# A fused two-layer perceiver kernel: context loaded first, rope sine in one wait, folds and second queries as fillers in other slots, sums joined on VectorE, other order in stage c

### Which function is being tuned?

```python
x = x + _L0_xattn_ref(_layernorm(x), ctx_512, ...)  # a: causal attention on 64 keys
x = x + _L0_attn_ref(_layernorm(x), ...)            # b: gated projection
x = x + _L0_ffn_ref(_layernorm(x), ...)             # c: 8 routed experts and two low-rank adapters
x = x + _L1_xattn_ref(_layernorm(x), ctx_512, ...)  # d: attention on 6272 context rows, 16 heads
x = x + _L1_attn_ref(_layernorm(x), ...)            # e: causal attention on 64 rows
x = x + _L1_ffn_ref(_layernorm(x), ...)             # f: 32 routed experts

def _L1_xattn_ref(hidden_q, kv_c, Wq, w_kc_q, w_kc_kv, W_qr, W_kr, Wo):   # stage d
    q_hk = (hidden_q @ Wq.T).reshape(Bv, Sv, H, K)
    q_big = jnp.einsum('bshk,hkq->bshq', q_hk, w_kc_q)
    q_big = _apply_rope(q_big, sin_q[None, :, None, :], cos_q[None, :, None, :])
    kv_r = _apply_rope(kv_c, sin_k[None], cos_k[None])
    q_r = jnp.einsum('bshq,hqr->bhsr', q_big, W_qr)
    k_r = jnp.einsum('bld,hdr->bhlr', kv_r, W_kr)
    scores = jnp.einsum('bshr,bhlr->bhsl', q_r, k_r)
    attn = jax.nn.softmax(scores, axis=-1)
    ctx_c = jnp.einsum('bhsl,bld->bhsd', attn, kv_r)
    ctx_lat = jnp.einsum('bhsd,hkd->bhsk', ctx_c, w_kc_kv)
    ctx = ctx_lat.transpose(0, 2, 1, 3).reshape(Bv, Sv, H * K)
    return ctx @ Wo.T
```

### What does the change do?

1. Loads: the context and the rope tables are issued ahead of the small vectors and `a_wo`; SP waits for both before it issues the expert weights of stage c.
2. Stage a: the work on `dt` goes behind the softmax. Stage b: all four sine products go ahead of the gate, so that only sums are left for stage c; fewer `keep_warm`.
3. Stage c: the adapters are joined to the third pair of experts instead of the fourth, the turning and down products go in two halves with two key groups between them, DVE adds the result of stage c after two key groups instead of four, and the rope sums leave the end of the routing.
4. Stage d, queries: the three early folds stand together ahead of the norm; the queries of heads 8 to 15, the last key group and the later folds go into slots behind single `max_scores`, and a `keep_warm` of 5 stands ahead of the first of them.
5. Stage d, loop: `weigh` and two `max_scores` go ahead of the scores of a step; DVE adds POOL's sum to its own (`join_sums`, `JOIN_TILE`), so `sum_columns` runs three times instead of six.

The diff, cut to its core:

```diff
-C_PAIR = (1, 2, 3, 0)
+C_PAIR = (1, 2, 0, 3)
+C_LORA_PAIR = 2
+C_SUM_BANK = 6
 QK_BANK = (5, 3, 4, 5)
 QHK_BANK = (6, 7, 4)
 QBIG_BANK = (2, 3)
 QWIDE_BANK = (3, 0)
 Q_BANK = (2, 4)
-FOLD_BANK = (2, 3, 2, 1, 2, 1, 2, 1)
+FOLD_BANK = (2, 3, 2, 1, 2, 1, 0, 4)
...
 SUM_BANK = 1
 QUERIES_STEP = 2
-DEN_STEPS, OUT_STEPS = (1, 3, 4, 5), (9, 12)
+JOIN_STEP, JOIN_TILE = 2, 44
+DEN_STEPS, OUT_STEPS = (5, 7), (11, 13)
 
 
...
 def summed_on_dve(u, t):
 
-    return (t in (6, 13), t in (6, 13, 20, 27), t % 3 != 1 or t > 42)[u]
+    return (t in (7, 14), t in (5, 12, 19, 25), t % 3 != 1 or t > 38)[u]
 
 
...
-W = dict(start=11, xT=3, d_xT=3, a_softmax=8, a_probs=2, a_o=2, a_oT=2, b_norm=4, b_gate=4, c_norm=9,
-         max=2, d_norm=2, max_row=1, e_norm=5, e_xT=2, e_softmax=14, e_probs=1, e_o=2, e_oT=2, f_norm=11)
+W = dict(start=11, xT=3, d_xT=3, a_softmax=8, a_probs=2, a_o=2, a_oT=2, b_norm=4, b_gate=2, c_norm=6,
+         max=0, q_high=5, d_norm=2, max_row=1, e_norm=5, e_xT=2, e_softmax=14, e_probs=1, e_o=2, e_oT=2, f_norm=11)
 
...
             load("awkv", a_wkv[:, :], dram["a_wkv"])
             load("awq", a_wq[:, :, :], dram["a_wq"])
+            load("ctx", ctx_sb[:, :, :], dram["ctx"])
+            load("rope", rope_sb[:, :, :, :], dram["rope"])
             load("b", dt_row[:, :], dram["dt"].partition_broadcast(P))
             load("b", columns, dram["columns"])
             load("b", temp, dram["temp"].partition_broadcast(P))
             load("awo", a_wo[:, :, :], dram["a_wo"])
-            load("ctx", ctx_sb[:, :, :], dram["ctx"])
-            load("rope", rope_sb[:, :, :, :], dram["rope"])
             load("wr", x_wqr[:, :, :], dram["x_wqr"])
             load("wr", x_wkr[:, :, :], dram["x_wkr"])
             load("bw", b_win[:, :, :], dram["b_win"])
             load("bw", b_wout[:, :, :], dram["b_wout"])
+
+            loaded(sp, "ctx")
+            loaded(sp, "rope")
...
 
 
+            act.preload_act_table(ACT.Exp)
+            softmax_exp("a")
+            probs_turned("a")
             act.wait_ge(ev("dt_min"), 1)
             act.activation(dt_e, dt_col, ACT.Exp, bias=dt_min, scale=-1.0).then_inc(ev("dt_exp"), 1)
             act.activation(dt_row[:, :], dt_row[:, :], ACT.Exp, bias=dt_min, scale=-1.0,
                            accum_out=dt_sum).then_inc(ev("dt_exp"), 1)
-            softmax_exp("a")
             act.preload_act_table(ACT.Sigmoid)
-            probs_turned("a")
 
...
@@ -540,6 +546,10 @@
                 act.wait_ge(ev("keysT"), n + 1)
                 act.activation(keys1[0:L + 2, at_k:at_k + w], bank(n % 2, w, rows=slice(0, L + 2)),
                                ACT.Copy).then_inc(ev("keys_high"), 1)
+
+            def keys_twice(n):
+
...
+            for n in range(2, 4):
                 keys_high(n)
+                keys_twice(n)
             for n in range(FOLDS_EARLY):
                 output_weights(n)
+            for n in range(4, 6):
+                keys_high(n)
+                keys_twice(n)
+            queries_back(0)
             keys_high(6)
-            queries_back(0)
-            keys_high(7)
             queries_back(1)
-            keys_high(8)
-            keys_high(9)
-            keys_high(10)
+            keys_twice(6)
+            for n in range(7, 10):
+                keys_high(n)
+                keys_twice(n)
+            queries_high(0)
+            for n in range(10, KGROUPS):
+                keys_high(n)
...
             queries_back(2)
-            keys_high(11)
-            queries_high(0)
-            keys_high(12)
-
+            output_weights(3)
             act.wait_ge(ev("qwide_psum"), 1)
             for half in range(2):
                 act.activation(q_wide[:, half, :, :],
                                bank(QWIDE_BANK[half], rows=slice(0, X_HALF)).rearrange("p (h s) -> p h s", h=GH),
                                ACT.Copy).then_inc(ev("q_wide"), 1)
-            for n in range(FOLDS_EARLY, X_H // 2):
-                output_weights(n)
-
-
+            output_weights(4)
+            output_weights(5)
             act.preload_act_table(ACT.Exp)
+            output_weights(6)
+            output_weights(7)
+
 
...
                     link(dve, dve.tensor_reduce(row_sum[:, hs], sc[:, hs, :], AX, ALU.add))
                 link(dve, dve.reciprocal(row_inv[:, 0:nh], row_sum[:, 0:nh]))
+                if t == "a":
+                    loaded(dve, "b")
+                    dve.tensor_reduce(dt_min, dt_row[:, :], AX, ALU.min).then_inc(ev("dt_min"), 1)
+                    dve.reciprocal(temp_inv, temp).then_inc(ev("temp_inv"), 1)
...
             loaded(dve, "ctx")
             loaded(dve, "rope")
-            rope_sin(0, 0)
-            rope_sin(0, 1)
+            for part in range(2):
+                rope_sin(part, 0)
+                rope_sin(part, 1)
...
             norm("c", res[:, :], nrm[:, :])
             turned_twice("c")
-            rope_sin(1, 0)
+            rope_sum(1, 0)
...
-            rope_sin(1, 1)
+            rope_sum(1, 1)
...
                 r = slice(half * S, half * S + S)
                 link(dve, dve.tensor_scalar(w_c[r, :], w_zone.rearrange("p (j e) -> p e j", e=2)[r, half, :],
                                             w_sum[r, :], None, ALU.mult))
-            rope_sum(1, 0)
-            rope_sum(1, 1)
             for j in range(C_E // 2):
                 dve.wait_ge(ev("c_silu"), j + 1)
...
@@ -879,9 +904,9 @@
                                   keys1[0:L, n * BANK:n * BANK + w].bitcast(F32),
                                   ALU.subtract).then_inc(ev("keys_low"), 1)
 
-            for n in range(KEYS_FIRST):
-                keys_low(n)
-            add_halves("c_sum", 1, 4, False)
+            keys_low(0)
+            keys_low(1)
+            add_halves("c_sum", 1, C_SUM_BANK, False)
 
             def rotate(part):
...
 
 
-            norm("d", res[:, :], nrm[:, :])
+            norm("d", res[:, :], nrm[:, :], lambda: keys_low(2))
+            keys_low(3)
             turned_twice("d", 5)
-            for n in range(KEYS_FIRST, KEYS_FIRST + 4):
+            for n in range(4, 7):
                 keys_low(n)
             rotate(0)
+            keys_low(7)
+            rotate(1)
             keys_low(8)
-            rotate(1)
-            for n in range(9, 12):
-                keys_low(n)
+            keys_low(9)
             dve.wait_ge(ev("q_high"), 1)
             dve.tensor_copy(q_hh[L:2 * L, 0:GQ], q_hh[0:L, 0:GQ].bitcast(F32)).then_inc(ev("q_high_twice"), 1)
             queries_low(0, q_lm0[0:L, :])
-            keys_low(12)
+            for n in range(10, KGROUPS):
+                keys_low(n)
...
                     dve.wait_ge(ev(done), n - 1)
+                    if u == 2 and t == JOIN_TILE:
+                        name, m = sums_done(u, last_sum(u, False))
+                        dve.wait_ge(ev(name), m)
+                        link(dve, dve.tensor_tensor(acc, acc, den_pool[u][:, :], ALU.add))
                     dst = den_dve[u][:, :] if t == last_sum(u, True) else acc
...
-                    dve.tensor_tensor(w_diff[:, :], q_max[:, 0, :], q_max[:, 1, :], ALU.subtract).then_inc(ev("w_diff"), 1)
+
+            def join_sums(u):
+
+                for mine in (True, False):
+                    name, n = sums_done(u, last_sum(u, mine))
+                    dve.wait_ge(ev(name), n)
+                dve.tensor_tensor(den_dve[u][:, :], den_dve[u][:, :], den_pool[u][:, :], ALU.add).then_inc(
+                    ev("den_joined"), 1)
 
...
                         if summed_on_dve(u, t):
                             sum_probs(u, t)
+                    if u and k == JOIN_STEP:
+                        join_sums(u - 1)
                     if u == 2 and k == DEN_STEPS[-1] + 1:
-                        dve.wait_ge(ev("den_cols"), 4)
...
@@ -1240,9 +1285,9 @@
             pe.wait_ge(ev("c_inh"), 1)
             pe.wait_ge(ev("kv_ones"), 1)
             pe.wait_ge(ev("roped"), 4)
-            for n in range(2):
-                turn_keys(n)
-            for n in range(2):
+
+            def turn_c(n):
+
                 pe.wait_ge(ev("c_mid"), 2 * n + 2)
                 for j in range(2 * n, 2 * n + 2):
                     for f in range(2):
@@ -1250,58 +1295,66 @@
                                            ident)
                 ins.then_inc(ev("c_midT_psum"), 1)
 
+            def down_c(n):
+
+                pe.wait_ge(ev("c_midT"), n + 1)
+                for j in range(2 * n, 2 * n + 2):
+                    for f in range(2):
+                        for e in range(2):
+                            pe.matmul(bank(C_SUM_BANK, D, rows=slice(e * S, e * S + S)), c_midT[:, j, f, e * S:e * S + S],
+                                      l0_down[:, f, 2 * j + e, :], start=(j + f == 0), stop=False)
+
+            turn_c(0)
+            turn_keys(0)
+            loaded(pe, "cdown")
+            down_c(0)
+            turn_c(1)
+            turn_keys(1)
             pe.wait_ge(ev("c_midT"), 2)
```

(181 more changed lines are left out.)

32 lines of the change are left out of this document (17 added, 15 removed).

### What does the profiler show before the change?

How to read it: one execution, slowest core, us unless ns; L and a number is a source line. 1 busy time by engine, 2 the same in 40 slices (tenths; PEclk the granted TensorE clock), 3 DMA queues, 4 the chain that set the end, 5 groups by cost and what they waited for, 6 DMA issues and landing times.

```text
span 299.2 us, 3989 instructions
## 1 busy us (share of the span) xinstructions
PE 275.2 (92%) x1518; PEld 154.2 (52%) x1518; DVE 171.9 (57%) x360; ACT 101.0 (34%) x187; POOL 88.6 (30%) x76
## 2 busy tenths in 40 slices
PE   8859999789979989999999997999999998999994
PEld 3326754449965456544555552474544454544441
DVE  2723768163644975875888884325574446765232
ACT  1311134376423433442444332444435520032110
POOL 1044000000006245766876864224243200000000
PEclk9995999999966999999999997999999999799999
DMA  5899999500000000029991000000000007000000
GB/s 151 306 422 410 431 426 421 223 0 1 2 0 0 2 0 0 3 74 438 321 246 37 0 0 0 2 0 1 0 2 1 0 0 291 0 2 0 0 2 9
DMA packets 5042, 31.61 MB, mean 106 GB/s; under 512 B 1088, under 2 KB 1536, under 8 KB 3264
## 3 DMA queue, kind: packets, MB, share of 16 engines
q1 hardware_dynamic: 5024, 31.36, 28.7%
HBM read 31.29 MB, written 0.07 MB: 105 GB/s over the span
## 4 chain that ended last, share of the span: by engine, by line
PE 72%; DVE 15%; DMA 5%; ACT 3%; SPq 2%; issue 1%; POOL 0%; DVEq 0%
PE ps L1394 16%; DVE key_max L937 9%; PE ps L1380 8%; PE ps L1364 6%; PE ps L1386 6%; DMA x_wkr<-x_wkr 5%; PE ps L1075 4%; PE ps L1534 3%; PE ps L1551 2%; PE ps L1302 2%; PE ps L1220 2%; PE ps L1142 2%; SPq L363 2%; PE ps L1279 2%; PE ps L1401 2%; PE ps L1322 2%
## 5 line engine op out<-in xcount | busy, mean ns | idle before, releaser
L456 POOL TENSOR_TENSOR den_pool<-den_pool,probs 128x512 f32<-128x512 f32 x54 | 69.5, 1288 | 48.7 <-ACT probs L615 44.1
L615 ACT ACTIVATE probs<-ps 128x512 f32<-128x512 f32 x98 | 54.2, 599 | 82.2 <-PE ps L1386 80.7
L937 DVE TENSOR_REDUCE key_max<-ps 128x1 f32<-128x484 f32 (+2 forms) x104 | 61.2, 651 | 23.2 <-PE ps L1364 22.8
L1394 PE MATMUL ps<-probs,kv 128*64 128x512 f32 x196 | 50.3, 624 | 0.0
L1364 PE MATMUL ps<-keys,q_hh 128*128 128x484 f32 (+2 forms) x104 | 39.5, 432 | 4.7 <-ACT keys L544 2.2
L1380 PE MATMUL ps<-q_hh,keys 128*128 128x512 f32 x98 | 40.8, 422 | 0.2 <-ACT probs L615 0.2
L1386 PE MATMUL ps<-q_lm,keys 66*128 66x512 f32 x98 | 38.5, 396 | 0.0
L950 DVE TENSOR_TENSOR ps<-ps,probs 128x512 f32<-128x512 f32 x33 | 23.1, 700 | 23.0 <-ACT probs L615 21.3
L1364 PEld LDWEIGHTS ps<-keys,q_hh 128*128 128x128 f32 x104 | 19.1, 197 | 23.9 <-DVE key_max L937 16.2
L1075 PE MATMUL ps<-warm_data 128*128 128x512 bf16 x99 | 29.3, 426 | 1.1 <-DVE warm_data L782 1.1
L1380 PEld LDWEIGHTS ps<-q_hh,keys 128*128 128x128 f32 x98 | 18.5, 189 | 16.3 <-issue 11.7
(11 more groups left out here) (236 smaller groups left out, 317.8 us busy)
## 6 DMA issues: line engine op xcount, KB each, us to landing
l_gu<-c_gu SPq DMA_DIRECT2D x2, 2048.0 KB, 20.4
l_gu<-f_gu SPq DMA_DIRECT2D x1, 3072.0 KB, 11.5
l_down<-f_down SPq DMA_DIRECT2D x1, 3072.0 KB, 27.6
l_gu<-f_gu SPq DMA_DIRECT2D x1, 2112.0 KB, 8.5
l_down<-c_down SPq DMA_DIRECT2D x1, 2048.0 KB, 24.1
x_wq<-x_wq SPq DMA_DIRECT2D x1, 2048.0 KB, 27.2
x_wo<-x_wo SPq DMA_DIRECT2D x1, 2048.0 KB, 33.5
ctx_sb<-ctx SPq DMA_DIRECT2D x1, 1568.0 KB, 9.1
```

What stands on the lines that cost most here:

```text
L456: pool.tensor_tensor(acc, acc, probs[:, (UNIT_BASE[u] + t) % PROBS, :], ALU.add).then_inc(ev(done), 1)
L615: act.activation(probs[:, n % PROBS, :], bank(SCORE_BANK[n % 3], GQ), ACT.Exp).then_inc(ev("probs"), 1)
L937: dve.tensor_reduce(key_max[:, UNIT_GROUP[u], j, k:k + 1], bank(MAX_BANK[n % 3], b - a), AX, ALU.max).then_inc(ev("key_max"), 1)
L1394: pe.matmul(bank(ACC_BANK[u], GQ, rows=slice((t % 2) * L, (t % 2) * L + L)), kv[:, UNIT_FIRST[u] + t, 0:L], probs[:, (UNIT_BASE[u] + t) % ...
```

### How fast was the old version?

| what | value |
|---|---|
| time before, median of 3 runs | 301.0 us (300.8 to 305.06) |
| the profiled execution, its own time | 300.96 us |
| its span in the profile | 299.2 us |
| PE busy | 275.2 us, 92% of the span |
| DVE busy | 171.9 us, 57% |
| ACT busy | 101.0 us, 34% |
| POOL busy | 88.6 us, 30% |
| PE in the chain that ended last | 72% of the span |
| DVE in that chain | 15% |

### What happened to the run time?

New time over old: 0.9544, so faster.

The changed kernel takes 286.43 us, median of 4 runs (284.67 to 287.2), against 300.9 us (297.93 to 305.06, 4 runs). The ratio is 0.9544, 95% interval 0.9494 to 0.9594: 4.6% faster. The granted clock of whole executions differs from one to the next in both kernels, so every ratio and every fit here leaves out disturbed executions (over 1.5% longer than the fastest of their kernel), and traces, four of which are of such executions (old loads, old order in the loop, no filler, join undone), are compared stretch by stretch.

A forecast was written before the change was run, and what follows sets the result against it. PE's program, 92% busy, was taken as the path almost throughout. Exp 8 us earlier, 3 us in the loop and 2.5 us of sum_columns made 13.5 us, less 1 us for join and waits: 288.5 us, range 282 to 296 us.

The forecast's parts named there:

- 8 forecast: Stage d, end of the maxima stage: exp starts 8 us earlier, from earlier queries and first-query pairs leaving the path.
- Context first gains nothing, since the key folds of stage a wait for `x_wkr` in either order: Loads, stage a: x_wkr lands at 21.8 us behind the same bytes in either order, so no gain.
- Stage c gains, queries start about 4 us earlier: Stage c into d: interleaved halves remove most waits; stage d's turn moves from 65.38 to about 62 us, queries about 4 us.
- 4.5 to 5.5 us forecast: Stage c: DVE should add the result near 57 to 58 us instead of 62.54 us.
- 3.4 us were forecast: Turn of stage d: three folds ahead of the norm hold it back, from 65.38 to about 62 us.
- 16 first-query pairs leave the path, 4 us more, and the maxima stage keeps its length: Stage d: 16 matmul pairs leave the path, about 4 us; as fillers they return, while idle time and the 5.38 us block go.
- Two maxima behind each weigh save 3 us, since DVE waits 16.4 us for maxima: Stage d loop: two maxima right behind each weigh should cut DVE's 16.4 us wait, saving about 3 us.
- Three `sum_columns` less, 2.5 us, and 1 us off for the join and new waits: Three sum_columns of 0.79 us or more go, 2.5 us; the join and new waits take back 1 us.
- The rival of the forecast: Loop: PE stalls about 0.3 us in some 24 steps, clock falls; with late folds 299 us; within 2% had chance 0.10.

### Why was the prediction right, and where its terms were not?

The forecast was 288.5 us with 282 to 296 us; measured were 286.43 us. The main cause of the gain is less work and a better order in TensorE's program: at equal granted clock the changed kernel is 9.1 ± 1.4 us faster (straight line of time on clock through 36 undisturbed executions of ten kernels). The means of these executions are 299.3 and 286.2 us; the rest of the difference, about 4 us, is clock: 0.019 more on average (0.982 against 0.963) at 206 us per 1.0. The two profiled executions say much the same. Of their 15.1 us, 7.4 us are work and order, compared at full clock: 2.60 us in stage c, 2.30 us in the queries and maxima of stage d, 0.27 us in the first two units and 2.26 us in the third. 4.3 us are half-clock time that is gone: 2.54 us in the queries and maxima, 1.72 us in the third unit. 3.36 us in stages a and b stay open between the two.

No single part of the change makes up the 9 us. Of the parts put back alone, the old order of stage c made the kernel 2.1 ± 1.3 us slower at equal clock, undoing the joined sums lost 0.9 us net in its trace, the old order in the loop 0.5 us, and the old order of loads nothing that can be measured. The 2.30 us of the queries and maxima are a comparison of two kernels that differ in all of that stage.

That the forecast came within 2.1 us is in part luck, since its terms erred both ways. In the traces the first row maxima of stage d, which release `exp`, came 10.80 us earlier (8 forecast), the first two units gained 0.27 us (3 forecast) and the third 3.98 us (2.5 forecast, with 1 us taken off for the join and new waits).

- **"Context first gains nothing, since the key folds of stage a wait for `x_wkr` in either order": held in the measured time.** With the old order of loads alone the kernel took 286.68 us, 0.0 ± 1.3 us slower at equal clock. The folds started at 21.81 us in the kernel before and at 21.55 us in the changed one. The reason given was too simple, though. The rope table comes 4 us earlier, the cosine product on POOL starts at 16.05 instead of 19.32 us, and in the changed kernel PE does not wait for the norm of stage b behind it; with the old loads put back it waited 1.16 us there. Stages a and b gained 3.36 us in the two traces. The kernel before has its clock at half behind its idle time of 2.81 us there; the changed kernel has not, but it has a half-clock stretch of its own at 10 to 14 us. The same code of these two stages took 36.38, 38.52 and 39.04 us in three other traces, against 37.65 us; so how much of the 3.36 us is order and how much a clock that differs from run to run stays open.
- **"Stage c gains, queries start about 4 us earlier": right in mechanism, too large in size.** The queries started 5.96 us earlier, but only 2.60 us of it from this part; 3.36 us come from the stages ahead of it. Counted from the turn of stage c (the transpose of its input), the sum was added 4.03 us earlier, near the 4.5 to 5.5 us forecast. The folds kept most of that from the turn of stage d, 1.74 us earlier where 3.4 us were forecast, and a wait of 0.85 us for the weight of the folds was not foreseen.
- **"16 first-query pairs leave the path, 4 us more, and the maxima stage keeps its length": the step that failed, though its sum came out.** From the first queries to the first maximum the trace gained 1.80 us (17.31 to 15.51), not 4, and the maxima stage did not keep its length but went from 21.05 to 18.01 us. With these queries put back ahead of the maxima, the stretch from the first queries to the row maxima took 32.36 us at full clock; with them in the slots, in the trace of the kernel with the old stage c, 31.96 us. By these two traces they are worth 0.4 us: in front they fill waits of PE for the rotated queries (0.50 and 1.25 us), and in the slots they cost PE time. The 4.84 us that this stretch gained are another sum: 38.36 us before; 34.26 us with fillers alone in the kernel before, so 4.10 us were its half-clock stretch; 31.96 us in the new order at full clock, so 2.30 us are order; 33.52 us in the changed kernel's profiled run, which lost 1.56 us to a half-clock stretch of its own.
- **"Two maxima behind each weigh save 3 us, since DVE waits 16.4 us for maxima": mis-sized.** DVE's wait for maxima went from 16.4 to 17.0 us. With the old order put back it was 18.7 us, the first two units took 76.58 us instead of 75.78, and the third 66.44 instead of 66.77: 1.7 us less wait gave half a microsecond in all. That a wait is long in the table did not make it the one that ends last.
- **"Three `sum_columns` less, 2.5 us, and 1 us off for the join and new waits": right in mechanism, somewhat large in size.** With the join undone the third unit was 1.7 us longer, its half-clock stretch taken off, but the first two units were 0.85 us shorter: 0.9 us net, where the two terms make 1.5 us.
- **Left out: the clock in the third unit.** Before, PE idled 1.79 us for the row maxima, and the next block took 3.63 us instead of 1.94 us; with a filler in that gap (and two in earlier stages) the third unit took 69.03 instead of 70.75 us. The changed kernel idles 0.54 us there and has no such stretch: 1.72 us that the forecast did not have. The gap shrank where the row maxima went to PSUM: DVE's step on them took 0.16 us instead of 1.18 us. That edit was not put back alone.

The rival of the forecast, stalls behind the moved `weigh` and a falling clock, showed only as the 0.33 us by which the third unit is longer in the new order.

### What carries over to other kernels?

Price a half-clock stretch apart from the work in it: the 5.38 us block looked like 5.4 us of work to be moved, and 2.5 us of it were clock. Moving work out of the path gains only what the old place did not have idle; here the queries had filled waits. Where whole times scatter by a per cent, cut the traces at the same instructions and compare stretches at the same granted clock, and fit time on clock before crediting a part with a microsecond.

### What did the runs show of the hardware?

- The clock fell after some short idle times of TensorE, and stayed down while it worked without a gap: after 2.17 us of idle time two whole pieces of 4 us at 0.50 with PE busy throughout, and in the trace with one filler added to the kernel before, 19 us at 0.50 with PE busy throughout. It did not fall after each: 2.14 us of idle time in stage c of the kernel before left it at 1.00. The Trainium skill (TensorE: Matmul & The Clock Gate, Part 1: The HAM clock gate) describes two levels, 1.2 and 2.4 GHz, and a throttle that is the default and that activity releases. The two levels agree with the rows (0.50 and 1.00); the release by activity does so only loosely, as the busy pieces at 0.50 show.
- A filler can close one gap and leave the total where it was: with 12 matmuls in the first gap the folds behind it took 2.64 instead of 3.75 us, but after the next gap, 1.09 us, the projection took 6.20 instead of 4.13 us. That the filler brought this about is not shown: without it, in another trace, the projection took 6.93 us.
- The same kernel's clock differs by execution. Stages a and b of the kernel before took 41.01 us and, with a filler that stands far behind them, 47.27 us, at a mean clock of 0.92 and 0.78; those of the changed kernel took 37.65 us and, in the traces of the old loop order and of the kernel without its filler, 49.04 and 46.50 us, at 0.91, 0.72 and 0.74.
- A VectorE operation on 128x4 values in SBUF took 1.25 and 1.18 us ahead of the second and third unit of the kernel before, while GpSimd was adding, the latter ending 0.03 us behind GpSimd's addition; ahead of the first unit, with GpSimd idle, it took 0.17 us. Where the changed kernel reads its maxima from PSUM instead, the same step took 0.16 us. That was not isolated.
